# A vision tower of patch embedding, attention and routed experts on one core: first loads in six parts, zeros multiplied at the start, steps reordered, pads spread

## The edit

The loads of the first chunk (its patches and the first weight) come in six parts instead of three, each with a semaphore of its own; a part of the constants and the attention's weights are loaded later. VectorE clears a piece of an array that is not yet in use, and TensorE multiplies it twice before the first chunk and twice behind it. The two token tiles of the first chunk now stand ahead of the second chunk's embedding. In steps without a token tile, filler work is put between the scores and the transposes of the values, and the first route layer goes into step 20. The pads of the expert regions, built at once by GpSimd after group 0, are built in halves in steps 4 and 10. The router's logits are turned by plain transposes, and their sum over four row blocks goes to VectorE. The first rows of the experts are turned before the last early shared output, in other banks. The last shared output and its store are done in halves.

```diff
-FIRST = 3
+SMALL = C_TRI
...
+PAD_AT = 4, 10
+
+EMBED_FREE = {(1, 0): 1, (1, 1): 2, (2, 0): 3, (2, 1): 5}
...
-            return bank[{(0, 1): 0, (1, 0): 3, (2, 0): 0}.get((j, m), 4)]
+            return bank[0 if j < 2 and m else 4]
...
-            for h in range(FIRST):
-                ks = slice(h * KP // FIRST, (h + 1) * KP // FIRST)
-                load(w1[:, ks, :], a["w1"][:, ks, :], f"first{h}_in")
+            for k in range(KP):
+                load(w1[:, k, :], a["w1"][:, k, :], f"first{k}_in")
...
             load_patch(1)
+            load(wqk, a["wqk"], "wqk_in")
             load_patch(2)
             load(rows[:, D:], a["rows"][:, D:].broadcast_to([P, 3 * D]), "rows_in")
             load(wv, a["wv"], "wv_in")
             load(wo, a["wo"], "wo_in")
+            load(const[:, SMALL:], a["const"][:, SMALL:], "late_const_in")
...
+                if i == CK - 1:
+                    for h, ready, n in ((0, S["half_ready"], 1), (1, S["acc_ready"], CK)):
+                        sp.wait_ge(ready, n)
+                        t = 2 * i + h
+                        sp.dma_start(a["acc"][t * P:(t + 1) * P, :], resid[:, t * D:(t + 1) * D]).then_inc(S["acc_in"], 16)
+                    continue
...
-                for h in range(FIRST):
-                    pe.wait_ge(S[f"first{h}_in"], 48 if h == 0 else 32)
+                for k in range(KP):
+                    pe.wait_ge(S[f"first{k}_in"], 48 if k == 0 else 32)
                     for m in range(CD):
-                        for k in range(h * KP // FIRST, (h + 1) * KP // FIRST):
-                            last = mm(embed_bank(0, m)[:, m * CHUNK:(m + 1) * CHUNK], w1[:, k, m * P:(m + 1) * P],
-                                      patch[0][:, k, :], start=k == 0, stop=k == KP - 1)
+                        last = mm(embed_bank(0, m)[:, m * CHUNK:(m + 1) * CHUNK], w1[:, k, m * P:(m + 1) * P],
+                                  patch[0][:, k, :], start=k == 0, stop=k == KP - 1)
                         if k == KP - 1:
                             last.then_inc(S["emb_done"], 1)
+
+            def keep_warm(count):
+
+                zeros = x_all[:, 0, T - 512:T]
+                for i in range(count):
+                    mm(bank[5][:, :], zeros[:, 0:P], zeros[:, :], start=True, stop=True)
...
                     token(TOKEN_IN[s])
                     scores(s)
                     probs_t(s - 1)
+                    values_two(s - 1)
+                    if unit:
+                        embed(*unit, range(0, 4))
+                    elif s > 15:
+                        keys_or_values(s)
+                    norm1_t(TOKEN_IN[s])
+                    if unit:
+                        embed(*unit, range(4, KP))
+                    elif s <= 15:
+                        keys_or_values(s)
+                    values(s - 1)
+                    if s - 1 in PROJECT_IN:
+                        norm2_t(PROJECT_IN[s - 1])
+                    if unit:
+                        keys_or_values(s)
+                    if s % 2 and s // 2 + 1 < PAIRS:
+                        queries(s // 2 + 1)
                 else:
                     probs_t(s - 1)
                     scores(s)
-                values_two(s - 1)
-                if unit:
-                    embed(*unit, range(0, 4))
-                if s > 15:
-                    keys_or_values(s)
-                if s in TOKEN_IN:
-                    norm1_t(TOKEN_IN[s])
-                if unit:
-                    embed(*unit, range(4, KP))
-                elif s <= 15:
-                    keys_or_values(s)
-                values(s - 1)
-                if s - 1 in PROJECT_IN:
-                    norm2_t(PROJECT_IN[s - 1])
-                if unit:
-                    keys_or_values(s)
-                if s % 2 and s // 2 + 1 < PAIRS:
-                    queries(s // 2 + 1)
+                    if unit:
+                        embed(*unit, range(0, 4))
+                    else:
+                        keys_or_values(s)
+                    values_two(s - 1)
+                    if unit:
+                        embed(*unit, range(4, KP))
+                    if s - 1 in PROJECT_IN:
+                        norm2_t(PROJECT_IN[s - 1])
+                    if unit:
+                        values(s - 1)
+                        keys_or_values(s)
+                        if s % 2 and s // 2 + 1 < PAIRS:
+                            queries(s // 2 + 1)
+                    else:
+                        if s % 2 and s // 2 + 1 < PAIRS:
+                            queries(s // 2 + 1)
+                        if s == GROUPS - 2:
+                            route_hidden(0)
+                        values(s - 1)
                 if s in PROJECT_IN:
                     project(PROJECT_IN[s])
 
+            pe.wait_ge(S["warm_set"], 1)
+            keep_warm(2)
             first_embed()
-            embed(1, 0)
+            keep_warm(2)
             token(0)
...
-            embed(1, 1)
+            embed(1, 0)
             norm1_t(0)
-            embed(2, 0, range(0, 3))
+            embed(1, 1, range(0, 2))
             norm1_t(1)
-            embed(2, 0, range(3, KP))
+            embed(1, 1, range(2, KP))
             keys(0)
             queries(0)
+            embed(2, 0)
+            scores(0)
             token(2)
-            scores(0)
             own_values(0)
             embed(2, 1)
             norm1_t(2)
             for s in range(1, GROUPS - 1):
                 step_a(s)
-            route_hidden(0)
...
-                    last = mm(bank[6 - j % 2][:, i * E:(i + 1) * E], logit_t[j % 2][:, i * P:(i + 1) * P], four[:, :],
-                              start=True, stop=True)
+                    last = nc.tensor.transpose(bank[6 - j % 2][:, i * P:(i + 1) * P], logit_t[j % 2][:, i * P:(i + 1) * P],
+                                               ident[:, :])
...
+                        b = 5 - j % 2 if j < CK - 1 else 5 - i
+                        last = mm(bank[b][:, i * D:(i + 1) * D], gh[1 - j % 2][:, c, i * P:(i + 1) * P],
                                   ws2[:, c, :], start=c == 0, stop=c == CH - 1)
+                    if j == CK - 1 and i == 0:
+                        last.then_inc(S["so_half"], 1)
+                        pe.wait_ge(S["acc_ready"], j)
...
-            for i in range(1, EARLY):
+            for i in range(1, EARLY - 1):
                 shared_hidden(i + 1)
                 shared_out(i)
-
-
-            pe.wait_ge(S["tabled"], 1)
-            pe.wait_ge(S["we1_in"], 16)
-            pe.wait_ge(S["late_in"], 32)
-            pe.wait_ge(S["shgelu_done"], EARLY + 1)
+            shared_hidden(EARLY)
...
+                if G.is_number(0):
+                    pe.wait_ge(S["acc_ready"], EARLY - 1)
+                if G.is_number(1):
+                    pe.wait_ge(S["acc_ready"], EARLY)
                 pe.wait_ge(S[f"xe{u4}_in"], 16 * G.use(4))
                 for c in range(CD):
-                    last = nc.tensor.transpose(bank[G.par][:, c * P:(c + 1) * P], xe[u4][:, c * P:(c + 1) * P],
+                    last = nc.tensor.transpose(bank[5 - G.par][:, c * P:(c + 1) * P], xe[u4][:, c * P:(c + 1) * P],
                                                ident[:, :])
                 last.then_inc(S["xet_done"], 1)
 
@@ -883,11 +920,17 @@
             def step_d(at):
                 if at(1).exists:
                     up(at(1))
-                if at(0).exists:
+                if at(0).exists and not at(0).is_number(0):
                     rows_t(at(0))
                 if at(2).exists:
                     down(at(2))
 
+            rows_t(Group(4, 0, 0, TILES))
+            shared_out(EARLY - 1)
+            pe.wait_ge(S["tabled"], 1)
+            pe.wait_ge(S["we1_in"], 16)
+            pe.wait_ge(S["late_in"], 32)
+            pe.wait_ge(S["shgelu_done"], EARLY + 1)
             pipeline(pe, step_d, 2, TILES, 4)
...
+                if s not in TOKEN_IN and s not in EMBED_AT:
+                    act_keys_or_values(s)
+                    act_exp(s)
+                    if s - 1 in PROJECT_IN:
+                        act_xn2t(PROJECT_IN[s - 1])
+                    act_attention(s - 1)
+                    return
...
-            load(const[:], a["const"], "const_in")
-            load(wqk, a["wqk"], "wqk_in")
...
+            load(const[:, 0:SMALL], a["const"][:, 0:SMALL], "const_in")
...
+            V.memset(x_all[:, 0, T - 512:T], 0.0).then_inc(S["warm_set"], 1)
...
-                then(V.tensor_copy(logit[:, both, :], bank[6 - j % 2][:, 0:2 * E].rearrange("p (g e) -> p g e", e=E)))
+                parts = bank[6 - j % 2][:, 0:2 * P].rearrange("p (g c e) -> p g e c", g=2, c=CH)[:, :, 0:E, :]
+                then(V.reduce_sum(logit[:, both, :], parts, AX.X))
...
+            G_.memset(pad[:], 0.0)
+            G_.memset(idle_pad[:], 0.0).then_inc(S["pad_steps"], 1)
...
-            def pads():
-                G_.memset(pad[:], 0.0)
```

(70 more changed lines are left out.)

## What the kernel has to compute

```python
h = silu(patches @ W1 + b1) @ W2 + b2                    # 768 -> 256 -> 256
h = h + attention(layernorm(h))                           # causal, scale 1/4, o_w.T and o_b behind it
xf = layernorm(h)
scores = softmax(gelu(xf @ gw1 + gb1) @ gw2 + gb2)        # 256 -> 512 -> 8
gates = scores kept at its 2 largest, 0 elsewhere
out = mlp(xf, Ws1, bs1, Ws2, bs2)                         # 256 -> 512 -> 256, gelu (tanh form)
for e in range(8):
    out = out + gates[:, e:e+1] * mlp(xf, We1[e], be1[e], We2[e], be2[e])
return h + out
```

## Where the time went without the edit

| | before |
|---|---|
| median of 3 runs | 521.56 us (521.5 to 521.74) |
| the profiled execution's own time | 523.25 us |
| its span in the profile | 521.4 us |
| TensorE busy (PE) | 491.1 us, 94% of the span |
| VectorE, ScalarE, GpSimd busy | 257.6, 192.9, 211.4 us |
| share of the chain that ended last | PE 85%, DVE 4%, POOL 3%, issue 2%, DMA 2% |
| PE busy in 0 to 13 us; 13 to 26; 26 to 39; 39 to 52 | 6.57; 12.38; 11.85; 10.83 us |
| granted TensorE clock in 39 to 52 us | 0.87 |
| PE busy in 312 to 495 us (experts) | 181.81 us |
| PE idle before the experts' first layer (line 868) | 1.2 us |
| end of the last shared output on PE; VectorE's add behind it | 518.01 us; 0.69 us |

### One profiled run, no edit

The page is one execution under the profiler, slowest core; times in us unless marked ns, Lnnn a source line. Parts: engine busy times, 40 slices in busy tenths (PEclk is TensorE's granted clock), DMA queues, the critical chain, the costliest instruction groups (busy, mean ns, idle before and its releaser), DMA issues.

```text
span 521.4 us, 13891 instructions
## 1 busy us (share of the span) xinstructions
PE 491.1 (94%) x4749; PEld 429.6 (82%) x4750; DVE 257.6 (49%) x694; ACT 192.9 (37%) x503; POOL 211.4 (41%) x273
## 2 busy tenths in 40 slices
PE   5998998999989998978999999999999999999997
PEld 4777877887878877766778888999999999999886
DVE  0554674667657757755345483233333333333192
ACT  1123343433442434343534432343434343434221
POOL 1236474555635656553337770123232323232200
PEclk9998999999999999999999999999999999999999
DMA  8821200149000000000562343121222222221392
GB/s 272 223 61 43 63 2 12 52 121 389 3 1 2 3 2 3 2 3 1 202 255 105 112 149 95 47 80 61 82 61 82 61 79 64 82 61 52 115 356 105
DMA packets 36242, 46.45 MB, mean 89 GB/s; under 512 B 11105, under 2 KB 31746, under 8 KB 35810
## 3 DMA queue, kind: packets, MB, share of 16 engines
q1 hardware_dynamic: 30370, 33.55, 20.2%
q0 software_dynamic: 3792, 10.51, 5.8%
q10 hardware_dynamic: 2032, 1.74, 1.0%
HBM read 31.70 MB, written 14.08 MB: 88 GB/s over the span
## 4 chain that ended last, share of the span: by engine, by line
PE 85%; DVE 4%; POOL 3%; issue 2%; DMA 2%; ACT 1%; SPq 1%; DVEq 0%; ACTq 0%; POOLq 0%
PE low L868 15%; PE high L879 14%; PE low L673 11%; PE high L567 9%; PE bank L514 6%; PE bank L818 6%; PE low L607 4%; PE high L632 3%; PE low L663 2%; PE low L621 2%; PE low L649 2%; DMA arena<-in_patch 2%; PE bank L539 2%; PE low L858 2%; PE low L514 1%
## 5 line engine op out<-in xcount | busy, mean ns | idle before, releaser
L1557 POOL DMA_INDIRECT away<-routed,etok x43 | 48.9, 1138 | 126.6 <-DVE routed L1409 126.6
L868 PEld LDWEIGHTS low<-routed,arena 128*128 128x128 f32 x688 | 83.4, 192 | 3.7 <-issue 1.6
L868 PE MATMUL low<-routed,arena 128*128 128x128 f32 x688 | 83.9, 275 | 1.2 <-ACT routed L1049 1.2
L879 PE MATMUL high<-arena,routed 128*128 x344 | 81.2, 379 | 0.0
L879 PEld LDWEIGHTS high<-arena,routed 128*128 128x128 f32 x344 | 62.1, 190 | 6.7
L1057 ACT ACTIVATE routed<-low,be1c 128x128 f32<-128x128 f32 x172 | 49.2, 368 | 20.1 <-issue 18.3
L1409 DVE TENSOR_TENSOR routed<-high,arena 128x256 f32<-128x256 f32 x43 | 18.3, 425 | 75.2 <-PE high L879 75.2
L567 PE MATMUL high<-x_all,wattn 128*128 128x216 f32 (+1 forms) x264 | 53.4, 350 | 1.6 <-ACT x_all L928 1.4
L567 PEld LDWEIGHTS high<-x_all,wattn 128*128 128x128 f32 x264 | 46.5, 194 | 3.3 <-ACT x_all L928 2.1
L973 ACT ACTIVATE arena<-low,cols 128x256 f32<-128x256 f32 x68 | 26.7, 476 | 55.9 <-PE low L673 55.8
L1489 POOL TENSOR_TENSOR arena<-arena,smax 108x576 f32<-108x576 f32 (+1 forms) x22 | 31.9, 1452 | 31.1 <-DVE smax L1109 31.1
(11 more groups left out here) (160 smaller groups left out, 777.9 us busy)
## 6 DMA issues: line engine op xcount, KB each, us to landing
routed<-slots SPq DMA_DIRECT2D x43, 132.0 KB, 2.2
we<-in_we SPq DMA_DIRECT2D x1, 4096.0 KB, 16.6
arena<-in_we SPq DMA_DIRECT2D x1, 4096.0 KB, 12.1
we<-away SPq DMA_DIRECT2D x9, 256.0 KB, 5.5
arena<-away SPq DMA_DIRECT2D x9, 256.0 KB, 5.8
out_acc<-resid SPq DMA_DIRECT2D x9, 256.0 KB, 6.6
slots<-pad SPq DMA_DIRECT2D x8, 132.0 KB
tokw<-in_w SPq DMA_DIRECT2D x4, 256.0 KB, 4.3
```

The costliest lines, as they stand in the source:

```text
L868: last = mm(bank[2 + G.par][:, c * P:(c + 1) * P], up_w[G.par][:, k, c * P:(c + 1) * P], xe_t[G.par][:, k, :], start=k == 0, stop=k == CD - 1)
L879: last = mm(bank[6 + G.par][:, 0:D], ehid_t[G.par][:, c, :], we2[:, ds(e * (CH * D) + c * D, D)], start=c == 0, stop=c == CH - 1)
L1557: G_.indirect_dma_start(out=away, out_offset=bass.IndirectOffsetOnAxis(ap=etok[G.r][:, 0:1], axis=0), in_=eout[G.r][:, :], in_offset=None) ...
```

## Expected

TensorE was taken to set the time, busy 491.1 of 521.4 us; 2.5 + 3.4 - 1 + 2.5 + 1 = 8.4 us gave 513 us. No range was given; the strongest way to the other side was 524 us.

## Measured

Run time went down by 1.5%.

The changed kernel takes 514.08 us (median of 4 runs, 513.29 to 515.03) against 521.65 us; the ratio is 0.9845, 95% interval 0.9826 to 0.9863. The profiled execution after took 513.66 us; that of before took 523.25 us at a mean granted clock of 0.996, while executions of it at a clock of 1.0 lay between 521.3 and 521.8 us, so about 1.6 of the 9.6 us between the two spans belong to that one execution.

What follows compares the result with a forecast made beforehand.

Steps and rivals of the forecast that it cites:

- the start: First chunk's matmuls: zeros during the wait for the first load bring the faster rate, six parts follow the loads; 2.5 us counted of 3.4.
- the logits: Router's logits turned by transposes: worth nothing.
- 1.4 us of clock: Step after the first softmax: projection behind the norm wait takes 4.34 us in place of 2.93; spreading pads gives back 1.4.
- 1 us to be given back: Two later steps, after the pads are spread: they give back 1 us of that gain.
- the turned first rows and the last output: First rows turned sooner and last output halved: worth 1 us together.
- the steps without a token: TensorE waits for the mask, 5.1 us over six times; filler between scores and values saves 2.5 us, softmax waits possible.
- The zeros: Multiplied during the first load's wait, they should bring 24 records from 9.2 us to the later rate of 5.8 us.
- Spreading the pads: Step after the first softmax: gives back about 2 us of idle time and 1.4 us of clock, less 1 us later.

## Afterwards

### Why the prediction was right in its total and wrong in its parts

The forecast was 513 us, 8.4 us less; measured were 514.08 us against 521.65, 7.6 us less. That the sum held is luck in its larger terms: the start was put at 2.5 us and gave nothing, the logits were put at nothing and gave 2.4 us. Smaller errors cancelled too: 1.4 us of clock that the typical execution never lost, against 1 us to be given back that was not, and 0.7 us more from the turned first rows and the last output.

**The main cause of the 7.6 us: TensorE, which bounds the kernel, lost idle time and records at three places.** (TensorE's timeline shows a 32-bit matmul as two records. Times "in the trace" compare when the same work begins in two profiled executions.) Pads out of the norm's way (with them built at once again the kernel took 517.05 us instead of 514.08, and the trace lost 2.5 us between the second and third scores); logits turned by transposes (517.16 us with the products again, 2.4 us in the trace); filler between scores and values in the steps without a token (516.23 us with the old order, 2.0 us in the trace in these steps and 0.3 us behind them). Some executions of these three kernels ran at a mean clock of 0.993 to 0.997 and none of the changed kernel's, so the medians are the rougher measure. The turned first rows and the halved last output add 0.9 and 0.8 us by the leads in the trace (0.9 us gained by the third expert tile, 0.8 us by the end); they were not tried alone.

**The start, forecast at 2.5 us, brought nothing.** With the old loads, no zeros and the old order of the first tokens the kernel took 513.38 us. The step that failed was to count time gained in the first chunk's matmuls as time gained at the end. The first chunk did end 2.15 us sooner, at 12.54 instead of 14.69 us. But the token work that now follows it needs that chunk's SiLU, so the next useful work began only 0.66 us sooner (14.65 against 15.31 us). At the first scores the lead was 1.7 us (28.40 against 30.12), because token tile 2 had been moved behind them, and the second scores began at 38.46 instead of 38.04. In the new order GpSimd, in program order, worked off token 2's norm and base ahead of the first softmax's subtraction (34.12 us, with its input there from about 31.4), and TensorE waited 2.33 us for a copy behind it, where before it waited 1.06 us. Putting the subtraction first on GpSimd, one line moved, cut this wait to 0.55 us and the time to 511.43 us, 1.95 us below the kernel with the old start by the medians. So the new start has something to give, and the reordering that came with it took it back.

**The zeros.** That they lift the rate of the first chunk was right in the profiled execution: by their durations (means of 388 and 379 ns) all 24 records ran at the upper clock level (2.4 GHz), where without the zeros about 10 ran at the lower (1.2 GHz). But it is no certainty: in two other profiled runs with the same zeros the first 8 records still ran at the lower level and the first scores began 1.1 to 1.4 us later. The Trainium skill, "TensorE: Matmul & The Clock Gate", Part 1, says that the number of slow first matmuls of one kernel varies from run to run; the traces agree, with 0 and 8 slow records at the same start.

**Spreading the pads, forecast to save 2 us of idle time and 1.4 us of clock and to give 1 us back later.** The idle time was about right (2.5 us). The 1.4 us of clock was a misreading: a projection of 4.34 us instead of 2.93 us in one execution was taken as a cost of every one. That execution was 523.25 us at a mean clock of 0.996; executions of the same kernel at 1.0 took 521.3 to 521.8. Whether the pads' place bears on how often the clock falls stays open: with the new start and the pads built at once, all six executions read 0.993 to 0.997. The giving back did not come: from the scores of group 2 to those of group 5, over step 4 with its half of the pads, the lead over before stayed at 3.5 us, and over step 10 at 4.3 us.

**The steps without a token, forecast at 2.5 us,** gave 2.0 us: 0.8 each in steps 5 and 11, which have embedding to put in between, and 0.4 us in steps 17 and 19, where most of the wait only moved on to the copies and the softmax.

**The logits, forecast at nothing, gave 2.4 us.** The prediction gave no reason for the nothing. One record of a transpose is even the longer one (near 295 ns, against 256 ns for the 8-column product), but a 32-bit product shows two records and a transpose one. 18 of 36 records went, and with the products put back the work behind the routing began 2.38 us later, in a stretch in which TensorE is busy throughout.

**The first rows and the last output, forecast at 1 us, gave 1.7 us** by the leads in the trace; alone they were not tried.

### What to carry to other kernels

Follow a lead to the next point where TensorE waits before counting it: time gained at one station is lost again if another engine, in its own program order, does something less urgent first. Count the records that an operation issues on the bounding engine, not the length of one, since records overlap: 36 of 256 to 260 ns each kept TensorE busy for 5.4 us, not 9.3. A stretch at a low clock in one trace is a cost of that execution; compare the clocks of several before it enters a sum.

### What the runs showed of the hardware that was not expected

The granted clock fell in some executions and not in others of the same kernel, and idle time alone did not decide it. In the profiled execution of before it read 0.79 between 44 and 52 us; TensorE had been busy for 2.99 and 2.83 us in the two stretches of 4 us ahead of that. After the change it was busy for 3.11 and 2.57 us in the stretches from 32 and 36 us, about as little, and the clock stayed at 1.00. With the pads built at once it was busy for only 2.05 us from 44 to 48 us, and the clock stayed at 1.00 there too. Stretches of before, and the one with the pads at once (PE busy, clock, DMA share, GB/s):

```profile
40.00:44.00 4.00, 2.83 (x18) 1.00 0.30 61
44.00:48.00 4.00, 3.00 (x56) 0.79 0.00 0
```

```profile
44.00:48.00 4.00, 2.05 (x10) 1.00 0.00 0
48.00:52.00 4.00, 3.93 (x66) 1.00 0.00 0
```

An operation of GpSimd, the subtraction over 108x576 values, took 2.46 us where it ran beside VectorE's product of two arrays (with the pads built at once, at 47.17 us), and 1.16 us for the same group in the changed kernel, at 42.21 us, although that product begins there too, at 42.99 us. The Trainium skill, "GPSIMD Engine Reference", 1. Specifications, says that GpSimd shares its memory interfaces with VectorE and contends with VectorE's instructions that read two inputs from there; here VectorE's product took 0.68 us where GpSimd was held up and 0.93 us where GpSimd was not, so one of the two gives way. Both outcomes recur: in the changed kernel's own trace the subtraction took 2.46 us at 63.22, 94.57 and 187.16 us, each time beside a product of 0.67 or 0.68 us. What decides which one gives way, no run here shows.
